# Causal self-attention: order of the row products, the causal mask and the score tiles within a unit

**Profiler page.** The page is one execution under the profiler, slowest core; times in us unless marked ns, Lnnn a source line. Parts: engine busy times, 40 slices in busy tenths (PEclk is TensorE's granted clock), DMA queues, the critical chain, the costliest instruction groups (busy, mean ns, idle before and its releaser), DMA issues. The chain is left out here.

```text
span 1419.9 us, 27146 instructions
## 1 busy us (share of the span) xinstructions
PE 1302.7 (92%) x10821; PEld 798.2 (56%) x10823; DVE 894.0 (63%) x2232; ACT 719.5 (51%) x1572; POOL 173.7 (12%) x223
## 2 busy tenths in 40 slices
PE   5799898889999989998899899999889999998998
PEld 5445464556544555455544554556337777776776
DVE  4668476754578666776577747864654777775343
ACT  1468433222258655775478446854343666664121
POOL 1203110200003220322023201321000000000000
PEclk9999799999999999999999999999996999999999
DMA  3200000200000000000000000001103000000000
GB/s 121 80 11 3 1 1 1 89 22 0 1 23 3 2 21 1 24 2 1 21 24 3 1 22 24 3 1 48 62 0 122 1 1 1 1 1 1 1 1 15
DMA packets 5452, 26.98 MB, mean 19 GB/s; under 512 B 656, under 2 KB 3024, under 8 KB 4560
## 3 DMA queue, kind: packets, MB, share of 16 engines
q1 hardware_dynamic: 5328, 25.26, 4.9%
HBM read 24.73 MB, written 0.52 MB: 18 GB/s over the span
## 5 line engine op out<-in xcount | busy, mean ns | idle before, releaser
L1037 DVE TENSOR_REDUCE minus_max<-ps 128x2 f16<-128x1024 f32 (+2 forms) x320 | 252.5, 826 | 70.9 <-PE ps L1027 70.6
L1461 ACT ACTIVATE scratch<-ps 128x512 f32<-128x512 f32 (+1 forms) x480 | 232.1, 536 | 67.8 <-PE ps L1356 61.8
L1435 POOL TENSOR_SCALAR_AFFINE_SELECT scratch<-scratch 128x512 f32<-128x512 f32 x160 | 100.5, 640 | 561.1 <-ACT scratch L1461 561.1
L1356 PE MATMUL ps<-stacks 32*128 32x512 f16 (+3 forms) x640 | 143.3, 304 | 0.0
L1720 PEld LDWEIGHTS ps<-weights,hidden 128*128 128x128 f32 x1088 | 127.0, 192 | 16.7 <-issue 16.7
L1370 PE MATMUL ps<-scratch,stacks 128*32 128x256 f32 (+2 forms) x1600 | 127.9, 400 | 5.3 <-DVE hidden L1293 5.3
L1720 PE MATMUL ps<-weights,hidden 128*128 128x128 f32 x1088 | 127.1, 275 | 0.0
L1021 PE MATMUL ps<-stacks 32*128 32x128 f16 (+3 forms) x640 | 98.5, 305 | 5.0 <-DVE scratch L1182 4.1
L1356 PEld LDWEIGHTS ps<-stacks 32*128 32x128 f16 x640 | 45.0, 92 | 101.9 <-ACT scratch L1461 48.7
L1799 DVE TENSOR_TENSOR hidden<-hidden,ps 128x512 f32<-128x512 f32 x72 | 49.3, 687 | 79.4 <-ACT hidden L1766 79.1
L1027 PEld LDWEIGHTS ps<-row_masks 32*128 32x128 bf16 x2560 | 90.1, 93 | 16.0
(11 more groups left out here) (322 smaller groups left out, 2369.4 us busy)
## 6 DMA issues: line engine op xcount, KB each, us to landing
weights<-in_l3f SPq DMA_DIRECT2D x1, 4184.0 KB, 13.3
weights<-in_l1f SPq DMA_DIRECT2D x1, 3076.0 KB, 10.4
weights<-in_l2b SPq DMA_DIRECT2D x4, 768.5 KB, 4.2
weights<-in_l2a SPq DMA_DIRECT2D x4, 707.5 KB, 4.1
weights<-in_l0f SPq DMA_DIRECT2D x1, 2756.0 KB, 9.1
weights<-in_l3x SPq DMA_DIRECT2D x1, 2126.0 KB, 7.8
weights<-in_l0x SPq DMA_DIRECT2D x1, 2114.0 KB, 10.7
weights<-in_l2f SPq DMA_DIRECT2D x1, 1616.5 KB, 7.0
```

The source lines that it names most:

```text
L1037: return core.nc.vector.tensor_reduce(core.minus_max[:, u % 2, i, first:first + HROWS + 1:HROWS], banks[:, :, 0:(i + 1) * P], AX.X, ALU.ma ...
L1356: last = nc.tensor.matmul(ring_bank(place_of_tile(n))[:, col:col + w], core.k_stack[head_rows(j), c, b * S + kt * P:b * S + (kt + 1) * P], ...
L1435: nc.gpsimd.affine_select(diagonal, diagonal, pattern=[[0, HPC], [1, P]], compare_op=ALU.is_ge, fill=0.0, base=0, channel_multiplier=-1).t ...
L1461: nc.scalar.activation(core.head_probs[:, (u % 2) * HPC + k % HPC, at:at + w], ring_bank(place_of_tile(n))[:, 0:w], ACT.Exp, scale=float(H ...
```

**Timings so far.**

| what | before |
|---|---|
| median of three | 1421.69 us |
| profiled execution, its own time | 1421.64 us |
| its span | 1419.9 us |
| PE busy | 1302.7 us (92%) |
| PEld busy | 798.2 us (56%) |
| DVE busy | 894.0 us (63%) |
| ACT busy | 719.5 us (51%) |
| POOL busy | 173.7 us (12%) |
| granted TensorE clock, mean | 0.979 |

**Reference program.**

```python
scores = jnp.einsum('bqhd,bkhd->bhqk', q, k) / np.sqrt(hd)
scores = jnp.where(causal, scores, jnp.finfo(scores.dtype).min)
attn = jax.nn.softmax(scores, axis=-1)
o = jnp.einsum('bhqk,bkhd->bqhd', attn, v).reshape(b, s, d)
```

**Modification.** In units after the first, the products of a group's rows are issued ahead of a score tile, and the mask matmuls behind it; for one of the two groups of a quarter a further score tile stands between the first two and the last two blocks of the mask. The first unit keeps the former sequence of row scores and score tiles. The pairs and tiles of the groups, and the order of the heads of the score tiles, are new everywhere; the work of each unit is the same.

```diff
-TILE_ORDER = (0, 3, 2, 1)
-GROUP_PAIRS = (1, 0, 1, 1, 0, 1, 0, 0)
-GROUP_TILES = tuple(TILE_ORDER[GROUP_PAIRS[:g].count(GROUP_PAIRS[g])] for g in range(GROUPS))
+GROUP_PAIRS = (1, 0, 0, 1, 0, 1, 0, 1)
+GROUP_TILES = (0, 3, 0, 3, 1, 2, 2, 1)
+MASK_BLOCKS = tuple(range(P // HROWS))
...
+    HEADS = (2, 0, 1, 3, 0, 1, 2, 3, 0, 1, 2, 3)
+    PARTS_BEHIND = {(0, 0): (1,), (0, 1): (2,), (1, 0): (3,), (1, 1): (4,)}
...
-                b, c, j = u // NC, u % NC, k % HPC
+                b, c, j = u // NC, u % NC, HEADS[k]
...
+            FIRST_HALF, SECOND_HALF = MASK_BLOCKS[:2], MASK_BLOCKS[2:]
             for u in range(UNITS + 1):
                 for quarter in range(QUARTERS):
                     groups, folded = early(u, quarter), u == UNITS - 1 and fold is not None
+                    two_first = u > 0 and bool(groups) and quarter == 2
                     if u < UNITS:
-                        scores(u, 3 * quarter)
-                        if groups:
+                        if u == 0:
+                            scores(u, 3 * quarter)
                             maxima(*groups[0])
+                        elif groups:
+                            rows(*groups[0])
+                        if u > 0:
+                            scores(u, 3 * quarter)
+                        if two_first:
+                            mask(*groups[0], FIRST_HALF)
+                            scores(u, 3 * quarter + 1)
+                            mask(*groups[0], SECOND_HALF)
+                        elif groups and u > 0:
+                            mask(*groups[0])
                         if quarter == 3 and u + 1 < UNITS:
                             turn_maxima(u + 1)
...
                     if u < UNITS:
-                        scores(u, 3 * quarter + 1)
+                        if u == 0:
+                            scores(u, 3 * quarter + 1)
+                            maxima(*groups[1])
+                        elif groups:
+                            rows(*groups[1])
+                        if u > 0 and not two_first:
+                            scores(u, 3 * quarter + 1)
+                            if groups:
+                                mask(*groups[1], FIRST_HALF)
...
-                    if u < UNITS:
-                        if len(groups) == 2:
-                            maxima(*groups[1])
...
                         scores(u, 3 * quarter + 2)
+                        if groups and u > 0:
+                            mask(*groups[1], MASK_BLOCKS if two_first else SECOND_HALF)
```

More of the change, by code:

```diff
@@ L1002, with row_products @@
 GROUPS = 2 * NTB
-TILE_ORDER = (0, 3, 2, 1)
-GROUP_PAIRS = (1, 0, 1, 1, 0, 1, 0, 0)
-GROUP_TILES = tuple(TILE_ORDER[GROUP_PAIRS[:g].count(GROUP_PAIRS[g])] for g in range(GROUPS))
+GROUP_PAIRS = (1, 0, 0, 1, 0, 1, 0, 1)
+GROUP_TILES = (0, 3, 0, 3, 1, 2, 2, 1)
+MASK_BLOCKS = tuple(range(P // HROWS))
 def head_rows(j):
     return slice(HROWS * j, HROWS * (j + 1))
-def row_scores(core, u, g, banks):
+def row_products(core, u, g, banks):
     nc = core.nc
@@ L1023, in row_scores, with row_mask @@
                          tile_position=(HROWS * j, 0))
-    for r in range(P // HROWS):
+def row_mask(core, g, banks, blocks=MASK_BLOCKS):
+    nc = core.nc
+    pair, i = GROUP_PAIRS[g], GROUP_TILES[g]
+    for r in blocks:
         for k in range(2):
@@ L1028, in row_scores @@
                                     core.row_masks[head_rows(j), 1, r, HROWS * r:P], start=False,
-                                    stop=(r == P // HROWS - 1), tile_position=(HROWS * j, 0))
+                                    stop=(r == MASK_BLOCKS[-1]), tile_position=(HROWS * j, 0))
     return last
+def row_scores(core, u, g, banks):
+    row_products(core, u, g, banks)
+    return row_mask(core, g, banks)
 def row_maxima(core, u, g, banks):
@@ L1314, in emptied, with rows @@
                     pe.wait_ge(*exp_ready.at(before - min((before + 1) // (TILES + 1), UNITS - 1)))
-            def maxima(u, g):
+            def rows(u, g):
                 n = group(u, g)
@@ L1326, in maxima, with mask @@
                     pe.wait_ge(*max_ready.at(n - 1))
-                row_scores(core, u, g, row_banks(n)).then_inc(*rows_ready.up(1))
+                row_products(core, u, g, row_banks(n))
+            def mask(u, g, blocks=MASK_BLOCKS):
+                last = row_mask(core, g, row_banks(group(u, g)), blocks)
+                if blocks[-1] == MASK_BLOCKS[-1]:
+                    last.then_inc(*rows_ready.up(1))
+            def maxima(u, g):
+                rows(u, g)
+                mask(u, g)
             def join_maxima(u):
@@ L1385, in _ @@
                     groups, folded = early(u, quarter), u == UNITS - 1 and fold is not None
+                    two_first = u > 0 and bool(groups) and quarter == 2
                     if u < UNITS:
-                        scores(u, 3 * quarter)
-                        if groups:
+                        if u == 0:
+                            scores(u, 3 * quarter)
                             maxima(*groups[0])
+                        elif groups:
[8 more added lines that the diff above has]
+                            mask(*groups[0])
                         if quarter == 3 and u + 1 < UNITS:
                             turn_maxima(u + 1)
-                    if u >= 1 and quarter < 2:
-                        values(u - 1, 1 + 2 * quarter)
+                    if u >= 1:
+                        for part in PARTS_BEHIND.get((quarter, 0), ()):
+                            values(u - 1, part)
                     if u < UNITS:
-                        scores(u, 3 * quarter + 1)
+                        if u == 0:
[7 more added lines that the diff above has]
+                                mask(*groups[1], FIRST_HALF)
                         if route is not None and u == UNITS - 1 and quarter == 0:
@@ L1412, in _ @@
                         scores(u, 3 * quarter + 2)
+                        if groups and u > 0:
+                            mask(*groups[1], MASK_BLOCKS if two_first else SECOND_HALF)
                     if u >= 1 and quarter == 2 and u < UNITS:
                         turn_raw(pe, u - 1)
-                    if u >= 1 and quarter < 2:
-                        values(u - 1, 2 + 2 * quarter)
+                    if u >= 1:
+                        for part in PARTS_BEHIND.get((quarter, 1), ()):
+                            values(u - 1, part)
                     if u < UNITS and quarter == 3:
@@ L1460, in _ @@
                     act.wait_ge(*scores_ready.at(n + 1))
-                    nc.scalar.activation(core.head_probs[:, (u % 2) * HPC + k % HPC, at:at + w],
+                    nc.scalar.activation(core.head_probs[:, (u % 2) * HPC + HEADS[k], at:at + w],
                                          ring_bank(place_of_tile(n))[:, 0:w], ACT.Exp, scale=float(HD) ** -0.5).then_inc(*exp_ready.up(1))
```

**Estimate beforehand.** The prediction took VectorE's 6.68 us per unit as the floor, at most 36 us in all; 0.4 us in each of 30 units gave 12 us, first units about 1 us either way, hence 1409 us, range 1392 to 1426 us.

**Outcome.** New time over old: 0.9951, so close to no change.

| what | before | after |
|---|---|---|
| median of five | 1421.04 us | 1413.87 us |
| ratio | | 0.9951 (0.9936 to 0.9966) |
| span of the profiled execution | 1419.9 us | 1410.4 us |
| a steady unit of self-attention (25 of the 30 units in the new order) | 7.88 us | 7.62 us |
| first unit of each of the five | 8.67 us | 8.89 us |

The kernel is 0.5% faster. The two spans differ by 9.5 us, and parts of that are hardly any of the change: 2.0 us are gained ahead of the first self-attention and 1.8 us between the start of its last unit and the second self-attention, and 1.6 us are lost behind the start of the last unit of all.

What follows compares the result with a forecast made beforehand.

Steps and rivals of the forecast that it cites:

- The score tile between the halves of the mask: A quarter's third score tile, 0.37 us of matmul formerly alone behind the mask, should run beside it; no separate gain given.
- Row products issued ahead fill time in which TensorE waits for Exp: In units in the new order, row products fill TensorE's waits for Exp, 4.8 us in four units; no separate gain.
- VectorE's work spread evenly: Each quarter gets five tiles' width; before, the first quarter took 2.45 us and the last 1.91; no separate gain.
- The floor and the third of it: VectorE's 6.68 us bounds a 7.88 us unit: at most 1.2 us to gain, a third taken, 0.4 us per unit.
- The first units: Only the groups' order is new in the first units: about 1 us more or less.
- The way to the slower side: Row products await VectorE's maxima, delaying scores and Exp: 0.1 us per quarter, 1434 us; slower by over 0.2%: chance 0.18.

Runs made afterwards that it cites:

- short maxima: The changed kernel with each reduction to row maxima taken over the last 128 keys of a head alone: 1410.15 us, timed once; steady unit 7.55 us.

**Why the prediction's range and direction held, and where its steps failed.**

The kernel got 0.5% faster (1421.04 to 1413.87 us, ratio 0.9951, 0.9936 to 0.9966). The main cause is that TensorE needs less time for the same work, because score tiles run beside row products and mask blocks that sit in other rows of its array. A block in the first quarter of a unit shows it, with the same three widths each time: row products of 384 columns, two score tiles of 512 columns and the mask took 0.64 us before, 0.62 us with the new sequence alone, and 0.41 us with the new sequence and the new pairs and heads. With these, and VectorE's tile widths still uneven, a steady unit of self-attention took 7.71 us in place of 7.88; the even widths brought it to 7.62. And with each tile's head moved into the same rows as its neighbours, and nothing else changed, it took 8.75 us. The gain itself is 0.27 us in each of 30 units, less 0.22 us lost in each of five first units, together 6.9 us.

**Where the gain lies.** It needs both halves of the change. The new tables of pairs, tile widths and heads alone brought 0.12 us per unit (7.76 us), the new sequence of instructions alone nothing (7.91 us), both together 0.27. The split of the mask is worth 0.12 us of it (7.74 us with the mask in one piece). On the new sequence, the choice of pairs and heads is worth 0.19 us and the even spread of tile widths 0.10 us (7.71 us with uneven widths). The 0.19 us include a swap of two tiles in the second quarter, which was not tested apart.

**The score tile between the halves of the mask** was forecast to run beside them, and it does: the two tiles and the row products of one group start together, and the block takes 0.47 us with the split and 0.56 us without (here with row products of 512 columns). The Trainium skill, page "TensorEngine Tiling (Array Packing)", section "Key Properties", says that different tiles of the array can run weight loads and matmuls in parallel; the 0.47 us against the 0.68 us of the same block with heads in the same rows agree with it. But the prediction said that the third tile of a quarter had its head mostly in rows that the mask doesn't use, and that was misread: it holds in two of four quarters, and the tile that it quoted as its example (the third head, beside a mask in the rows of the third and fourth) is one of the two in which the rows are shared. With the new sequence on the former tables these two tiles still share rows, and in the first quarter's block one starts 0.26 us behind the other. The weight that the prediction gave to the sequence belonged in good part to the tables.

**"Row products issued ahead fill time in which TensorE waits for Exp"** is a step that failed. The profile named 4.8 us of such waits in four units of the kernel before, three gaps of the weight loads in each unit: 0.62, 0.41 and 0.17 us. But the matmuls issued ahead of each gap were still streaming. The longest of the three:

```profile
452.78 0.16 PEld L1370 LDWEIGHTS ps<-scratch,stacks 128*32 128x32 f32 x8 [0.23 <-issue]
452.78 0.85 PE L1370 MATMUL ps<-scratch,stacks 128*32 128x384 f32 x8
453.56 0.09 PEld L1356 LDWEIGHTS ps<-stacks 32*128 32x128 f16 x1 [0.62 <-ACT scratch L1461]
453.56 0.39 PE L1356 MATMUL ps<-stacks 32*128 32x512 f16 x1
```

The loads are idle from 452.94 to 453.56 us, while the matmuls by the values run from 452.78 to 453.63 us (their end is modelled by the profiler). So the remark that goes with the profile before, that waits behind a busy PE are seen before its weight loads, doesn't hold here. Behind matmuls by the values the gap was 0.20, 0.41 and 0.62 us for 128, 256 and 384 columns, whatever engine was named as the releaser. With the tables alone the sum stayed at 4.8 us although the unit got shorter; in the changed kernel, with VectorE's work nearly halved, the same gaps stayed and changed their names. There was little to fill: row products ahead of the score tile are worth 0.02 us per unit (7.76 to 7.74).

**VectorE's work spread evenly** was forecast to help, and it does, by 0.10 us per unit. In the changed kernel with uneven widths VectorE has six reductions of 5.66 us together in a row, and TensorE's matmuls stall once a unit for 0.38 us behind them; that quarter takes 1.80 us for 1.67.

**The floor and the third of it.** The prediction took VectorE's 6.68 us as the floor and a third of the 1.2 us above it, 0.4 us. The term was mis-sized: 0.27 us were measured. And VectorE wasn't what the rest stood on: with its busy time cut from 26.8 to 15.2 us in four units, a unit got only 0.07 us shorter, all of it in the quarter in which the maxima are joined. What limits the changed unit is in part open. In its first two quarters the matmuls are called busy in all 3.83 us; that TensorE's own stream sets them is read from this, and was not tested. The third quarter takes 1.67 us as before the change. ScalarE is busy in all of it, but so it is where that quarter takes 1.56 us (tables alone), 1.61 (mask in one piece) or 1.80 (uneven widths), so its busy share doesn't say what sets that quarter.

**What of the forecast was luck.** The direction and one mechanism, tiles beside the mask, were right. The size of the forecast, 12 us, was a share taken of the distance to a floor that didn't bind, and part of it was to come from filling waits that weren't there. That the 7.2 us of the medians fell within the range owes as much to its width, 1392 to 1426 us, as to the reasoning.

**The first units** were left open at about 1 us more or less in all; they lost 5 x 0.217 = 1.1 us, and the tables alone lose the same 0.22 us each. In the former sequence, which that unit keeps, the eighth score tile now stands directly ahead of row products in the same rows: one of the two products starts 0.23 us behind the other, and the block takes 0.57 us, where it took 0.36 us before. That is about the whole loss; a kernel with this one group's pair put back was not run.

**The way to the slower side** was row products that hold up score tiles when VectorE is late, at 0.1 us in each quarter. It exists, as the 0.38 us stall with uneven widths shows. In the changed kernel it cost at most the 0.07 us per unit that the short maxima gave back.

**What to carry to other kernels.**

When small matmuls in strips of the array's rows follow each other, write down which rows each one uses before judging an order: here the wrong choice of heads cost 1.13 us in a unit of 7.6, more than four times what the whole change gained. A gap in the weight loads is a wait only if the matmuls are idle too; look at the same place in the timeline of PE, and see whether the gap keeps its length when the engine that it names gets faster. And where work alternates between two buffers, spread the wide pieces: uneven widths cost 0.10 us per unit here.

**What the runs showed of the hardware.**

Shared rows cost 0.094 us for each of 12 tiles, close to the most that was expected, 0.1 us. In the kernel with heads in the same rows the weight load of the first score tile of the block was recorded at 451.59 us, while the products in the same rows ran from 451.58 us, and its matmul started at 451.81 us. So for this tile it was the stream that queued up and not the load. The Trainium skill, page "TensorE: Matmul & The Clock Gate", section "Step-by-step: what each phase is for", says that a load can go ahead of running matmuls if it goes to the background weight buffer; the early load agrees with that, but which buffer it went to is not seen in the trace. The second tile's load came at 451.87 us, where with rows apart it came with the first; so not every load went ahead.

A steady unit repeats within 0.01 us in all five self-attentions of a trace, while the time of the whole kernel varies by several us. Differences of 0.1 us per unit were plain in one profile where ten timed runs hardly separated them.
